# Four convolution taps of each tile's third block moved behind the products on the turned tile

## The chip, the cores and the metric

The kernel runs on the 8 NeuronCores of one Trainium2 chip. Each core computes one of the 8 images of the batch, with the same program and no traffic between cores. The metric is the device time of the slowest core, in microseconds.

## What is computed

Two layers on x of shape (8, 64, 64, 384), each behind a group norm and each added to its input. The first is a Mamba-2 style mixer, the second a ratio of box sums.

```python
# layer 0 on xf = group_norm(x), L = 4096 tokens
zxbcdt = xf @ W_in                       # z (768), xBC (800), dt (12)
dt  = softplus(dt + dt_bias)
xBC = silu(depthwise_conv_3x3(xBC) + b_conv)
x_inner, B_state, C_state = split(xBC)   # 12 heads x 64, 16, 16
y, _ = ssd_minimal_discrete(x_inner * dt[..., None], -exp(A_log) * dt, B_state, C_state, 64)
y = y + x_inner * D_param
y = layer_norm(y) * gamma + beta
x = x + (y * silu(z)) @ W_out
# layer 1 on g = group_norm(x): box sums over 5 columns of the image and 20 channels
x = x + box(box(g) ** 2) / (box(box(g * g)) * norm)
```

## The kernel before

An image of 64 x 64 positions is cut into 8 tiles (`TILES`) of 8 image rows, 512 positions (`TT`). A tile is worked off in 4 blocks (`SUBS`) of 128 tokens, which are also the chunks of the scan. `walk_scan` runs over tiles `t` and blocks `i`, and each engine has a function `slot(t, u, i, ...)` that lists what it does in one block. The order on an engine is the order in which its `slot` writes it; engines wait for each other through counting semaphores only. With i = 2 the third block is meant, with i = 3 the fourth.

While the scan works on tile t, the same blocks prepare tile t+1. Its 768 channels are six chunks of 128. ScalarE stores a projected chunk into `conv_in` and makes the product with the first of nine taps, VectorE adds the other eight (`conv`, L1117, with the operation in L1130: `conv_in` times a weight, plus `conv_out`, all in SBUF), and ScalarE applies the SiLU. VectorE takes the chunks as three pairs of 16 taps. Which taps stand where is written out in the table `CONV_PARTS`: a row for each block, and in it four parts of (pair, from, to). `left` is the number of tiles still to come; the last tile has no next one and so no taps.

In a block the engines do this:

- TensorE turns the block's tokens (L697 to L702, into the PSUM tensor `turned`; semaphore `x_transposed`), makes the decay sums of three groups of four heads (L724, from `a_tri`), projects a z part (L567) or the output (L580) and the next tile (L528, L545), then turns `bc_scaled` (L732). For L732 it waits for `x_transposed_read`, which VectorE signals with `x_dt`. Behind it stand the turning of the last block's y (L589), the direct part (L670), the part of the state (L675), the mixed products (L682), which read `mix` and `x_dt`, and the state's product (L762).
- VectorE, in the order of its `slot` (L1251): the output's addition, `conv_part(0)`, the three products `bc_m`, `bc_scaled`, `x_dt` that read `turned` and one SBUF tensor each (L1277 to L1281), `conv_part(1)`, the three products `mix` times `bc_m` (L1293), `conv_part(2)`, in the third block `x_lo` (L1094, behind ScalarE's `x_hi`), `gained` (L1304, behind TensorE's L762) and `state` (L1308), in the third block `conv_part(3)` here, else before `gained`, and the statistics of y (L1316 to L1324). In the fourth block the first part is `bc_conv`, nine taps on a smaller tensor (L1146, L1149).
- GpSimd: six selects that make `a_tri` (L436; they read `a_hi` or `a_lo`), two as soon as TensorE's first decay sum is done and four behind them, with the two small steps of the layer norm's root between (L408, L410, behind VectorE's `ln_vm`); in odd blocks `xz_lo` (L423); at the end the gate product (L418, `gate` times `y_affine`), behind ScalarE's `y_affine`. Both of these read two SBUF tensors.
- ScalarE: exponentials of the decay sums into `mix`, `y`, `cs` (behind L732), `state_diag`, then with the SiLU table the gates, `y_affine`, in the third block `x_hi`, stores of `conv_in`, and the SiLUs of the next tile's chunks (`SILUS`: 2 and 3 in the third block, the small one, 4 and 5 in the fourth). The next block begins with a table load for the exponential, and in a first block `cz`.

Of the kernel before, what the change touches and what calls it, by code (L numbers as in the profile page):

```python
# [61 lines left out]
TPP = 2 * (TAPS - 1)  # L62
# [6 lines left out]
CONV_PARTS = [  # L69
    [[], [(0, 0, 4)], [(0, 4, 10)], [(0, 10, 14)]],  # L70
    [[(0, 14, TPP), (1, 0, 3)], [(1, 3, 6)], [(1, 6, 10)], [(1, 10, 12)]],
    [[(1, 12, TPP)], [(2, 0, 2)], [(2, 2, 7)], [(2, 7, 10)]],
    [[(BCP, 0, TAPS)], [(2, 10, 13)], [(2, 13, TPP)], []],
]
SILUS = [(), (0, 1), (2, 3), (BC, 4, 5)]
# [1362 lines left out]
```

How the kernel before makes its waits and increments, by code:

```python
        @block.sync  # L345
# [15 lines left out]
            def slot(t, u, i, first=False, top=False, left=0):
                if i % 2 == 1:
                    h = i // 2
                    e.wait_ge(out_added, START + t * 4 + h * 2)
                    e.dma_start(xres[:], A["x"][t, :, :, h * HALF:(h + 1) * HALF]).then_inc(residual_loaded[h], 16)
            walk_scan(slot)
            e.wait_ge(y_summed, START + NSUB)
            for name in GN_CONSTS:
                e.dma_start(bufs[name], A[name]).then_inc(gn_consts_loaded, 16)
            e.wait_ge(out_added, START + 4 * TILES)
            for name in L1_CONSTS:
                e.dma_start(bufs[name], A[name]).then_inc(bands_loaded, 16)
            for t in range(TILES):
                for i in range(SUBS):
                    e.wait_ge(l1_out, START + t * SUBS + i + 1)
                    e.dma_start(A["out"][t, i * P:(i + 1) * P], out_b[:, i]).then_inc(out_stored[i], 16)
            for i in range(SUBS):
                e.wait_ge(out_stored[i], START + 16 * TILES)
# [1 line left out]
        @block.gpsimd  # L386
# [5 lines left out]
            e.memset(bc_in[:], 0.0)  # L392
            e.memset(state_diag[:], 0.0)
            e.memset(state[:], 0.0).then_inc(buffers_cleared, 1)
            e.memset(minus_half[:], -0.5).then_inc(minus_half_set, 1)
            e.memset(tiny[:], TINY).then_inc(tiny_set, 1)
            e.wait_ge(minus_half_set, 1)
            def root(n):
# [4 lines left out]
            def ln_root(sp):  # L404
                e.wait_ge(y_var, sp + 1)
                e.wait_ge(y_normed, START + sp)
```

## Time and profile before

| | |
|---|---|
| median of 3 runs | 918.56 us (918.45 to 936.22) |
| the profiled execution | 919.42 us |
| its span, slowest core | 917.7 us (all cores 913.2 to 917.7) |
| mean granted clock of the cores | 0.961 to 0.966 |
| busy: PE, PEld | 811.7 us (88%), 699.4 us (76%) |
| busy: DVE | 717.6 us (78%) |
| busy: ACT | 556.9 us (61%) |
| busy: POOL | 382.8 us (42%) |
| chain that ended last | PE 75%, DVE 14%, all others 3% or less |

PE is TensorE's matmuls, PEld its weight loads, DVE VectorE, ACT ScalarE, POOL GpSimd. The span runs from the first to the last instruction of the slowest core; the rest of the execution's time lies around it. A tile takes about 83 us. Tile 2, on which most rows below lie, has its third block from 318.2 to 335.1 us and its fourth from there to 358.9.

### The profile page before, as it was taken

How to read it: one execution, taken by the hardware profiler on the slowest of the kernel's cores; microseconds unless marked ns; L12 is line 12 of the kernel's file. 1: busy time of each engine (PE TensorE's matmuls, PEld its weight loads, DVE VectorE, ACT ScalarE, POOL GpSimd, SP SyncE). 2: the span in 40 equal slices, each digit the busy share in tenths (PEclk: the TensorE clock that was granted, in tenths of full speed). 3: DMA queues.
4: the chain of work that ended last, by engine and by line, in shares of the span. 5: the costliest groups of instructions: out<-in, count | busy, mean ns of one | idle time of the engine just before them, and what ended most of it. 6: DMA issues, size and time to landing. Idle time of an engine off the chain costs nothing.

```text
span 917.7 us, 15114 instructions; the slowest of 8 cores (913.2 to 917.7 us)
## 1 busy us (share of the span) xinstructions
PE 811.7 (88%) x5690; PEld 699.4 (76%) x5690; DVE 717.6 (78%) x1128; ACT 556.9 (61%) x1080; POOL 382.8 (42%) x397
## 2 busy tenths in 40 slices
PE   0394398999999999999999999999999898699996
PEld 0242286888888888878888888888778787599995
DVE  4689889979779897989788798979884431378996
ACT  0145547685765766576766766675755653178885
POOL 2109226245434443443453355344434521046655
PEclk9998599999999999999999999999999998699998
DMA  8700000000000000000000000000000000001111
GB/s 252 219 1 0 1 1 1 1 19 1 18 1 19 1 19 18 2 18 1 19 1 18 1 19 17 2 19 1 18 1 19 16 2 23 16 35 62 61 53 69
DMA packets 17911, 24.42 MB, mean 27 GB/s; under 512 B 2832, under 2 KB 14128, under 8 KB 17584
## 3 DMA queue, kind: packets, MB, share of 16 engines
q1 hardware_dynamic: 17840, 23.46, 8.2%
q8 instruction: 46, 0.75, 0.4%
q14 instruction: 25, 0.20, 0.1%
HBM read 17.16 MB, written 6.29 MB: 26 GB/s over the span
## 4 chain that ended last, share of the span: by engine, by line
PE 75%; DVE 14%; SPq 3%; ACT 3%; issue 3%; DMA 1%; POOL 1%; DVEq 0%; POOLq 0%; ACTq 0%
PE proj L580 12%; PE proj L567 10%; PE proj L528 9%; PE y_sums L682 8%; DVE conv_out L1130 7%; PE turned L803 5%; PE y_sums L670 4%; PE y_sums L675 4%; PE ring L724 4%; PE ring L813 3%; PE y_sums L813 2%; PE turned L589 2%; PE turned L697 2%; PE ring L762 2%; SPq L360 2%
## 5 line engine op out<-in xcount | busy, mean ns | idle before, releaser
L1130 DVE SCALAR_TENSOR_TENSOR conv_out<-conv_in,w_conv,conv_out 128x512 f32<-128x512 f32 x368 | 303.1, 885 | 0.0
L436 POOL TENSOR_SCALAR_AFFINE_SELECT a_tri<-a_hi 128x512 fp32r<-128x512 f32 x96 | 74.2, 773 | 177.7 <-PE ring L724 177.7
L418 POOL TENSOR_TENSOR gate<-gate,y_affine 128x768 f32<-128x768 f32 x32 | 77.2, 2413 | 129.1 <-ACT y_affine L843 129.1
L580 PE MATMUL proj<-gate,w_out 128*128 128x256 f32 x540 | 127.2, 386 | 0.0
L580 PEld LDWEIGHTS proj<-gate,w_out 128*128 128x128 f32 x540 | 101.4, 192 | 13.5
L682 PEld LDWEIGHTS y_sums<-x_dt,mix 128*128 128x128 f32 x768 | 98.2, 192 | 10.0
L682 PE MATMUL y_sums<-x_dt,mix 128*128 128x64 f32 x768 | 95.9, 268 | 0.0
L1304 DVE TENSOR_TENSOR gained<-ring,pair_mask 96x256 f32<-96x256 f32 x32 | 13.4, 418 | 103.1 <-PE ring L762 103.1
L843 ACT ACT_TABLE_LOAD x66 | 84.7, 1283 | 2.5 <-PEq L1430 1.3
L436 POOL TENSOR_SCALAR_AFFINE_SELECT a_tri<-a_lo 128x512 fp32r<-128x512 f32 x96 | 80.9, 843 | 0.0
L843 ACT ACTIVATE gate<-proj 128x512 f32<-128x512 f32 x48 | 28.4, 592 | 82.4 <-PE proj L567 82.4
L843 ACT ACTIVATE mix<-ring 128x512 f32<-128x512 f32 x96 | 53.8, 592 | 32.7 <-PE ring L724 32.7
L843 ACT ACTIVATE y_affine<-turned,chan 128x128 f32<-128x128 f32 x192 | 70.2, 463 | 1.0 <-PE turned L589 1.0
L1293 DVE TENSOR_TENSOR mix<-mix,bc_m 128x512 f32<-128x512 f32 x96 | 66.1, 740 | 5.1 <-ACT mix L843 5.0
L724 PE MATMUL ring<-a_tri,after_r 128*128 128x512 f32 x192 | 59.5, 419 | 8.4 <-ACT mix L843 5.5
L423 POOL TENSOR_TENSOR xz_lo<-xb,xz_hi 128x768 fp32r<-128x768 f32 x15 | 29.5, 1965 | 83.6 <-ACT xz_hi L843 83.6
L843 ACT ACTIVATE cs<-ring 96x256 f32<-96x256 f32 x32 | 12.2, 381 | 78.2 <-PE ring L732 78.2
L567 PE MATMUL proj<-xz_hi,w_z_hi 128*128 128x256 f32 x288 | 54.0, 296 | 0.0
L803 PE MATMUL turned<-xres,conv_out 128*128 128x128 f32 x384 | 50.2, 282 | 0.4 <-ACT conv_out L843 0.4
L843 ACT ACTIVATE conv_out<-proj 128x384 f32<-128x384 f32 x86 | 36.3, 493 | 22.2 <-PE proj L794 22.2
L567 PE MATMUL proj<-xz_hi,w_z_lo 128*128 128x256 f32 x288 | 49.7, 280 | 0.0
L567 PE MATMUL proj<-xz_lo,w_z_hi 128*128 128x256 f32 x288 | 49.6, 280 | 0.0
(172 smaller groups left out, 1817.9 us busy)
## 6 DMA issues: line engine op xcount, KB each, us to landing
xb<-in_x SPq DMA_DIRECT2D x8, 768.0 KB, 13.5
xres<-in_x SPq DMA_DIRECT2D x16, 384.0 KB, 3.5
out<-gate SPq DMA_DIRECT2D x32, 192.0 KB, 1.9
gate<-in_w_xbc SPq DMA_DIRECT2D x1, 1152.0 KB, 11.4
w_out<-in_w_out SPq DMA_DIRECT2D x1, 1152.0 KB, 10.6
x_dt<-in_w_z SPq DMA_DIRECT2D x2, 384.0 KB, 6.9
y<-in_w_z SPq DMA_DIRECT2D x1, 384.0 KB, 8.3
xres<-in_band_c SPq DMA_DIRECT2D x1, 220.5 KB, 2.7
```

What stands on the lines that cost most here:

```text
L418: e.tensor_tensor(v, v, y_affine[:], ALU.mult).then_inc(rows_gated, 1)
L436: e.affine_select(a_tri[:, n % 2, part].rearrange("p (h l) -> p h l", h=HG), a.unsqueeze(2).to_broadcast([P, HG, P]), pattern=[[0, HG], [1 ...
L528: mm = e.matmul(proj[0][:], w[:, k, c * P:(c + 1) * P], x[:, k], start=(n == 0 and k == 0), stop=(n == len(parts) - 1 and k == KC - 1))
L567: mm = e.matmul(proj[1][:, c * HALF:(c + 1) * HALF], w[:, k, (2 * q + c) * P:(2 * q + c + 1) * P], x[:, k], start=(n == 0 and k == 0), sto ...
L580: mm = e.matmul(proj[1][:, n * HALF:(n + 1) * HALF], w_out[:, k, m * P:(m + 1) * P], gate[:, h, k], start=(k == 0), stop=(k == ZC - 1))
L682: return e.matmul(y_sums[:, h // (HEADS // 2), at:at + HD], mix[:, h // HG, (h % HG) * P:(h % HG + 1) * P], x_dt[:, i % 2, h * HD:(h + 1) ...
L724: mm = e.matmul(ring[j % 2], after_r[:], a_tri[:, (s * NG + j) % 2, part], start=(part == 0), stop=(part == 1))
L803: mm = e.matmul(turned[:, n, k * P:(k + 1) * P], src[:, i % 2, k * P:(k + 1) * P], band, start=True, stop=True)
L813: mm = e.matmul(l1_sums(i)[:, n, BAND_LO[k]:BAND_HI[k]], src[:, i % 2, k * P:(k + 1) * P], band_c[:, k, 0:BAND_HI[k] - BAND_LO[k]], start= ...
L843: return e.activation(out, in_, func, **kw)
L1130: e.scalar_tensor_tensor(out=acc, in0=conv_in[:, c, dy:ROWS + dy, dx:dx + W], scalar=w_conv[:, c, tap:tap + 1], in1=acc, op0=ALU.mult, op1 ...
L1293: e.tensor_tensor(v, v, bc_m[:].unsqueeze(1).to_broadcast([P, HG, P]), ALU.mult).then_inc(mix_ready, 1)
```

## The change

In the row of `CONV_PARTS` for the third block, the four taps 12 to 15 of pair 1 leave part 0, which is then empty, and stand first in part 1. The table is read on VectorE alone. TensorE's, ScalarE's, GpSimd's and SyncE's instructions and their order are the same as before, and so are all semaphores; a later tap still waits for the earlier one of its chunk.

```diff
 CONV_PARTS = [
     [[], [(0, 0, 4)], [(0, 4, 10)], [(0, 10, 14)]],
     [[(0, 14, TPP), (1, 0, 3)], [(1, 3, 6)], [(1, 6, 10)], [(1, 10, 12)]],
-    [[(1, 12, TPP)], [(2, 0, 2)], [(2, 2, 7)], [(2, 7, 10)]],
+    [[], [(1, 12, TPP), (2, 0, 2)], [(2, 2, 7)], [(2, 7, 10)]],
     [[(BCP, 0, TAPS)], [(2, 10, 13)], [(2, 13, TPP)], []],
 ]
```

VectorE's rows in the third block of tile 1, with the piece of the difference; the rows of tiles 0 to 6 differ in the same way (`xb` and `stats` are the output's addition, `conv_out` the taps):

```order
 L1158 TENSOR_TENSOR xb<-proj1,xres 128x256 [waits residual_loaded1,out_projected]
 L1163 BN_STATS stats<-xb 128x6 [waits out_added]
+L1277 TENSOR_TENSOR bc_m<-turned,upto 128x128 [waits x_transposed]
+L1278 TENSOR_TENSOR bc_scaled<-turned,to_from 128x384
+L1281 TENSOR_TENSOR x_dt<-turned,dt 128x768
 L1130 SCALAR_TENSOR_TENSOR conv_out<-conv_in,w_conv,conv_out 128x512 [waits conv_tap] x4
-L1277 TENSOR_TENSOR bc_m<-turned,upto 128x128 [waits x_transposed]
-L1278 TENSOR_TENSOR bc_scaled<-turned,to_from 128x384
-L1281 TENSOR_TENSOR x_dt<-turned,dt 128x768
 L1130 SCALAR_TENSOR_TENSOR conv_out<-conv_in,w_conv,conv_out 128x512 [waits conv_first_tap] x2
 L1293 TENSOR_TENSOR mix<-mix,bc_m 128x512 [waits decay_exps_ready,x_transposed_read]
```

The three products moved ahead of the four taps, so that six taps now lie between `x_dt` and `mix` where two did. What stands behind, up to the fourth block's products, is as before; these are VectorE's rows of the changed kernel there, from the end of a third block on:

```order
L1304 TENSOR_TENSOR gained<-ring,pair_mask 96x256
L1308 SCALAR_TENSOR_TENSOR state<-state,e_all,gained 96x128 x2
L1130 SCALAR_TENSOR_TENSOR conv_out<-conv_in,w_conv,conv_out 128x512 x3
L1316 BN_STATS ln_st<-y_sums 128x6 x2
L1319 BN_AGGR ln_mv<-ln_st 128x2
L1323 TENSOR_SCALAR ln_vm<-ln_mv 128x1
L1324 TENSOR_SCALAR ln_vm<-ln_mv 128x1
L1146 TENSOR_SCALAR bc_acc<-bc_in,w_conv 128x128
L1149 SCALAR_TENSOR_TENSOR bc_acc<-bc_in,w_conv,bc_acc 128x128 x8
L1277 TENSOR_TENSOR bc_m<-turned,upto 128x128
L1278 TENSOR_TENSOR bc_scaled<-turned,to_from 128x384
L1281 TENSOR_TENSOR x_dt<-turned,dt 128x768
```

Nothing moved among these; they queue behind whatever the third block's taps take.

## Rows read from the trace of the kernel before

**Rows 1.** Waits of TensorE, whole span: us in total, times, longest.

```profile
PE ring L732 <- DVE x_dt L1281: 7.9, 7, 1.2
```

**Rows 2.** Time line, TensorE, third block of tile 2: start, us, engine, line, operation.

```profile
319.13 0.46 PE L702 MATMUL turned<-cz,bc 32*128 32x128 f32 x2
...
324.42 0.51 PE L567 MATMUL proj<-xz_hi,w_z_lo 128*128 128x256 f32 x3
326.10 0.42 PE L732 MATMUL ring<-ident,bc_scaled 128*96 128x128 f32 x2 [1.16 <-DVE x_dt L1281]
```

**Rows 3.** Chain that ended last, tile 2: start, us, what.

```profile
323.40 1.12 DVE conv_out L1130
...
329.81 0.84 PE y_sums L682 x8
...
347.55 0.22 PE ring L732 x2
```

**Rows 4.** Time line, VectorE, third block of tile 2 to the fourth's products.

```profile
321.42 3.10 DVE L1130 SCALAR_TENSOR_TENSOR conv_out<-conv_in,w_conv,conv_out 128x512 f32<-128x512 f32 x4
324.44 0.28 DVE L1277 TENSOR_TENSOR bc_m<-turned,upto 128x128 f32<-128x128 f32 x1
...
327.31 1.88 DVE L1293 TENSOR_TENSOR mix<-mix,bc_m 128x512 f32<-128x512 f32 x3
329.12 3.39 DVE L1130 SCALAR_TENSOR_TENSOR conv_out<-conv_in,w_conv,conv_out 128x512 f32<-128x512 f32 x5
333.60 2.22 DVE L1094 TENSOR_TENSOR x_lo<-xb,x_hi 128x1536 fp32r<-128x1536 f32 x1 [1.10 <-ACT x_hi L843]
335.75 0.41 DVE L1304 TENSOR_TENSOR gained<-ring,pair_mask 96x256 f32<-96x256 f32 x1
...
336.72 2.07 DVE L1130 SCALAR_TENSOR_TENSOR conv_out<-conv_in,w_conv,conv_out 128x512 f32<-128x512 f32 x3
...
345.55 0.95 DVE L1281 TENSOR_TENSOR x_dt<-turned,dt 128x768 f32<-128x768 f32 x1
```

**Rows 5.** Time line, GpSimd, third block of tile 2 and the fourth's beginning.

```profile
320.34 0.64 POOL L436 TENSOR_SCALAR_AFFINE_SELECT a_tri<-a_hi 128x512 fp32r<-128x512 f32 x1 [4.49 <-PE ring L724]
...
322.81 1.16 POOL L436 TENSOR_SCALAR_AFFINE_SELECT a_tri<-a_hi 128x512 fp32r<-128x512 f32 x1
...
324.96 0.63 POOL L436 TENSOR_SCALAR_AFFINE_SELECT a_tri<-a_hi 128x512 fp32r<-128x512 f32 x1
...
332.28 1.94 POOL L418 TENSOR_TENSOR gate<-gate,y_affine 128x768 f32<-128x768 f32 x1 [6.09 <-ACT y_affine L843]
339.43 0.64 POOL L436 TENSOR_SCALAR_AFFINE_SELECT a_tri<-a_hi 128x512 fp32r<-128x512 f32 x1 [5.22 <-PE ring L724]
```

**Rows 6.** Time lines, GpSimd's gate product beside VectorE's taps, tiles 0 and 2.

```profile
148.05 1.80 POOL L418 TENSOR_TENSOR gate<-gate,y_affine 128x768 f32<-128x768 f32 x1 [1.76 <-ACT y_affine L843]
148.08 2.32 DVE L1130 SCALAR_TENSOR_TENSOR conv_out<-conv_in,w_conv,conv_out 128x512 f32<-128x512 f32 x1
...
290.10 4.54 POOL L418 TENSOR_TENSOR gate<-gate,y_affine 128x768 f32<-128x768 f32 x1 [6.10 <-ACT y_affine L843]
286.28 6.70 DVE L1130 SCALAR_TENSOR_TENSOR conv_out<-conv_in,w_conv,conv_out 128x512 f32<-128x512 f32 x10
```

**Rows 7.** Time lines, first block of tile 2: GpSimd's first select, VectorE's taps.

```profile
278.30 0.64 POOL L436 TENSOR_SCALAR_AFFINE_SELECT a_tri<-a_hi 128x512 fp32r<-128x512 f32 x1 [5.76 <-PE ring L724]
280.54 4.01 DVE L1130 SCALAR_TENSOR_TENSOR conv_out<-conv_in,w_conv,conv_out 128x512 f32<-128x512 f32 x4
```

**Rows 8.** `x_lo` by its line: shortest, median and longest in ns.

```profile
L1094 DVE TENSOR_TENSOR x_lo<-xb,x_hi x7: 1759/2221/2229, 48.3 to 583.2; 128x1536 fp32r<-128x1536 f32 x7
```

**Rows 9.** Time line, VectorE, third block of tile 6.

```profile
667.92 0.42 DVE L1304 TENSOR_TENSOR gained<-ring,pair_mask 96x256 f32<-96x256 f32 x1 [2.68 <-PE ring L762]
```

**Rows 10.** Time lines, end of tile 2: VectorE's last taps, ScalarE's SiLUs and `cz`.

```profile
351.66 2.33 DVE L1130 SCALAR_TENSOR_TENSOR conv_out<-conv_in,w_conv,conv_out 128x512 f32<-128x512 f32 x3
354.84 1.32 ACT L843 ACTIVATE conv_out<-conv_out,b_conv 128x512 f32<-128x512 f32 x2
...
359.36 0.28 ACT L843 ACTIVATE cz<-ring 128x128 f32<-128x128 f32 x1 [1.69 <-PE ring L554]
```

## The prediction

> **What bounds the kernel now.** The page comes first: TensorE is busy for 88% of the span and leads the chain that ended last, VectorE is at 78%. A mean over stages does not say where the 12% lie, so the next view is the list of waits [rows 1]: TensorE stood seven times before L732, 7.9 us in all, for `x_dt`, the last of VectorE's three products on the turned tile. The time line of TensorE at one of them [rows 2], in the third block of tile 2, shows the pattern: the turned tile is complete at 319.13 + 0.46 = 319.59, the last z matmul ends at 324.94, and the next matmul starts at 326.10, after 1.16 us idle. Six of the seven waits are this one, in tiles 1 to 6 (6 x 1.16 = 7.0 of the 7.9); the seventh, 0.9 us, is in the second block of tile 0, which the change does not touch. The third block of tile 0 has none, and tile 7 has no such taps.
>
> The time line of VectorE in the same stretch [rows 4] says why `x_dt` is late: `conv_part(0)`, four taps from 321.42, stands before the products and takes 3.02 us up to where the first product starts (324.44). Nothing is idle there. VectorE is idle only later, 1.10 us before `x_lo` at 333.60, where it waits for ScalarE's `x_hi`. The chain [rows 3] gives the two places where TensorE next needs VectorE: the mixed products at 329.81, which read `mix`, and L732 of the fourth block at 347.55, which needs that block's `x_dt` (345.55 + 0.95 = 346.50, so 1.0 us early, less 0.06 for the hand-over as at 326.04 to 326.10).
>
> **What the change moves.** No instruction is added or removed, on any engine; in seven third blocks four taps go behind three products. The taps are needed by the SiLUs of channels 2 and 3, which ScalarE does behind `x_hi` (over by 333.6, or 332.4 with a TensorE that is 1.16 ahead); the taps end by 327, so those SiLUs cost nothing. The three products start at 321.42 instead of 324.44, and `x_dt` ends at 323.02. TensorE goes through at 324.94. **First term: -1.16 us in each of tiles 1 to 6, 7.0 us in all.**
>
> If nothing else changed length, six taps would now lie between `x_dt` and `mix` instead of two, VectorE's sum up to `mix` would be the same, and `mix` would still start at 327.31 (three in 1.88 us, so the first is ready at about 327.99), 0.66 us ahead of the mixed products (329.81 - 1.16 = 328.65). The rest of VectorE's block would gain from the idle 1.10.
>
> But GpSimd's work does not move with the taps. Ten taps with nothing beside them take 6.70 us [rows 6], 0.66 from one to the next and 0.73 for one alone; four would take 0.73 + 3 x 0.66 = 2.72. In the third block they take 3.10, one being held for 0.38 by a select of `a_tri` (the 1.12 of [rows 3]), and the selects beside taps take 1.16 where those beside the products, which read PSUM, take 0.63 [rows 5]. Now the taps come where the selects are. The first block shows that very order, products and then four taps [rows 7]: 4.01 us, all four held, 1.29 us together. From GpSimd's first select to the first tap are 2.24 us there (278.30 to 280.54) and 2.60 here (320.34 to 322.94), so GpSimd is 0.36 further on and one select is past: I take three held taps, 1.14 us against 0.38 before. `mix` starts 0.76 later, its first third is ready at 328.75, and TensorE waits 0.1 to 0.3 us; I take 0.2. Bounds of this term: no tap held more than now, 0; all four, +0.15 more.
>
> Next on VectorE's queue are five taps, `x_lo`, and `gained`. GpSimd's gate product follows ScalarE's `y_affine`, which follows L732, so it comes 1.16 earlier, at 331.12. There it used to start as the last of the five taps ended (332.28), and only `x_lo` felt it: 2.22 us where the fastest `x_lo` takes 1.76 [rows 8], so 0.46. Now it falls among the taps (329.86, 330.52, 331.19, ...). What that costs is shown twice [rows 6], and the two disagree: at 148.05, 0.03 us before a tap started, the gate product ran in 1.80 and the tap took 2.32, 1.58 too much; at 290.10, 0.15 before the next tap, it stood behind all taps that were queued (4.54 us) and delayed none. Here it comes 0.07 before a tap, nearer to the first. So VectorE loses 1.58, wins the idle before `x_lo` (1.10, and 0.08 by which one operation starts before the last has ended) and the 0.46. `gained` then starts 0.76 + 1.58 - 1.18 - 0.46 = 0.70 late. Behind it three taps (336.72) ran free before; GpSimd's two selects of the fourth block, which follow TensorE, came at 339.43 and now come 1.0 earlier, at 338.4, inside the taps that have moved to 337.4 to 339.5. One more tap is held: +0.38.
>
> So the fourth block's `x_dt` ends 1.08 later, at 347.58, and TensorE, which would be there at 346.55, starts L732 at 347.64 against 347.55. **Second term: the 1.16 us come back as a wait in the fourth block, and 0.1 us with them, in tiles 1 to 5: +0.1 x 5 = +0.5 against before.** Bounds: with the gate product behind the taps `x_dt` is 0.4 to 0.8 late, and a tile wins 0.6 to 0.2; with one held tap more it loses 0.5.
>
> Tile 6 has no `x_lo`, and VectorE is idle 2.68 us before `gained` [rows 9]. There 0.76 + 1.58 fit in, and the tile keeps 1.16 - 0.2 = 1.0. Tile 0 has no wait to lose: 0.
>
> A further cost may come in the fourth block: GpSimd's `xz_lo` falls beside `mix` and the gate product beside the last three taps; if both hold VectorE, those taps end 3.7 late, at 357.7. The SiLUs behind them [rows 10] start at 354.84, 0.85 after the last tap has ended (351.66 + 2.33), and ScalarE is idle 1.69 before `cz`: 2.5 us late cost nothing; beyond that `cz`, behind a table load, is late, and TensorE waits about 0.25. As likely as not, 0 to +1.3, so +0.6.
>
> **Sum.** 919.42 (the profiled execution's own time) + 0.5 - 1.0 + 0.6 = 919.5. That execution is 0.86 above the median of the runs, 918.56; from the median, 918.66, so I say 918.6. A measurement of this kernel tells about 2% from no change, 18 us, so none of this can be called faster or slower.
>
> **The page that bears on it.** The row to weigh is the held tap and the held select (1.12 for 0.73, 1.16 for 0.63) [rows 3, 5]. The Trainium skill, page "SBUF — State Buffer", section "SBUF: two separate sides", says that VectorE's operations with two SBUF inputs and GpSimd's that read SBUF exclude each other, that whichever starts first keeps the port for the whole instruction, and that the other is blocked fully. The trace agrees with it at the taps and at 148.05, but not at 290.10, where taps issued after the gate product went ahead of it. By the rule the gate product always holds one tap, which gives the sum above; by the row of 290.10 a tile would win 0.2 to 0.6.
>
> **Rivals.**
> *The gate product stands behind the taps*, as at 290.10, in tiles 1 to 5. For it: 0.07 us ahead of a tap lies between the two cases. Then 5 x 0.4 + 1.0 = 3.0 won: 915.6 (914.6 to 916.6).
> *The whole wait goes.* VectorE has work to spare elsewhere and GpSimd's collisions cost what they cost now, with no carry to the fourth block: 918.56 - 7.0 = 911.6. Against it: the first block, which holds all four taps each time, and the slack of only 1.0 us at 347.55.
> *Slower.* In the fourth block of tiles 1 to 5 one more tap or `mix` is held than I counted. It decides from `x_dt` there being over 1.1 us late; each 0.38 then lies on the path whole, and with the late SiLUs at full price: 918.6 + 5 x 0.38 + 0.6 = 921.1.
>
> **How the numbers follow.** The wait passes to the fourth block, 918.6: 0.55 (its own range 917.3 to 920). Gate product behind the taps, 915.6: 0.2. The whole wait goes, 911.6: 0.1. Slower, 921.1: 0.13. Anything else: 0.02. The range, 914.4 to 920.9, takes in the first two and the near part of the last. No case reaches 2% on either side: faster 0.01, within 2% 0.98, slower 0.01.
>
> **What would show it.** In the list of waits: `x_dt` before L732 is still there about six times and near 1 us, but at times of fourth blocks. In VectorE's time line of a third block: `x_dt` ends 1.6 us after its first product starts; three of the four moved taps at 1.12; no idle before `x_lo`, whose length falls from 2.22 to 1.8; one of the next five taps at 2.3. If GpSimd's gate product takes 4 us instead, the second case holds. If L732 has no wait in either block, the third; then my count of held taps was wrong. If the SiLUs of channels 4 and 5 end after 358.9, the last term was not small.

## The result, and the profile after

| | before | after |
|---|---|---|
| median of the runs | 918.59 us (8 runs, lowest 917.58) | 915.59 us (8 runs, lowest 915.24) |
| after / before | | 0.997, 95% interval 0.9959 to 0.9981 |
| span, slowest core | 917.7 us | 913.9 us |
| busy: PE, DVE | 811.7, 717.6 us | 812.8, 735.5 us |

The changed kernel is 3.0 us faster: the interval leaves out 1, though the gain is far from 2%. The forecast was 918.6, no gain. Some executions of any kernel fall into a slower state (two of the eight before, one after); the medians below and all ratios are of the others, here 918.51 and 915.51. The page after (its busy line, the chain's shares, the row of the taps):

```profile
PE 812.8 (89%) x5690; PEld 698.5 (76%) x5690; DVE 735.5 (80%) x1128; ACT 557.4 (61%) x1080; POOL 387.8 (42%) x397
...
PE 63%; DVE 25%; issue 3%; SPq 3%; ACT 3%; DMA 1%; POOL 1%; DVEq 0%; POOLq 0%; ACTq 0%
...
L1130 DVE SCALAR_TENSOR_TENSOR conv_out<-conv_in,w_conv,conv_out 128x512 f32<-128x512 f32 x368 | 324.6, 945 | 0.0
```

The same instructions take VectorE 17.9 us more (735.5 against 717.6): that is time in which it was held, most of it in the taps (885 ns of mean before, 945 after). Its share of the chain went from 14% to 25%. The list of TensorE's waits, whole span (us in total, times, longest):

```profile
PE y_sums L682 <- DVE mix L1293: 2.1, 6, 0.4
...
PE ring L732 <- DVE x_dt L1281: 0.9, 1, 0.9
```

Of the seven waits of [rows 1] only the one of tile 0 is left; six small ones for `mix` are new, one in each third block of tiles 1 to 6. TensorE's time line in tile 2, to be read against [rows 2]:

```profile
323.24 0.51 PE L567 MATMUL proj<-xz_hi,w_z_lo 128*128 128x256 f32 x3
323.60 0.38 PE L732 MATMUL ring<-ident,bc_scaled 128*96 128x128 f32 x2
...
327.62 1.10 PE L682 MATMUL y_sums<-x_dt,mix 128*128 128x64 f32 x8 [0.36 <-DVE mix L1293]
...
340.29 5.34 PE L580 MATMUL proj<-gate,w_out 128*128 128x256 f32 x24
345.75 0.42 PE L732 MATMUL ring<-ident,bc_scaled 128*96 128x128 f32 x2
```

The same time line before, at the mixed products and at the fourth block's L732:

```profile
329.64 1.00 PE L682 MATMUL y_sums<-x_dt,mix 128*128 128x64 f32 x8
...
347.39 0.38 PE L732 MATMUL ring<-ident,bc_scaled 128*96 128x128 f32 x2
```

L732 now starts 0.36 us behind the last three z matmuls' start (323.24 to 323.60), where it took 1.68 (324.42 to 326.10, [rows 2]): 1.32 won. The times from one block's L732 to the next one's show where it goes. Each is the difference of two such starts in TensorE's time line; tiles 1 to 5 agree within 0.04 us:

| from L732 of block | before | after |
|---|---|---|
| 1 to 2 | 23.38 | 23.38 |
| 2 to 3 | 19.49 | 18.17 |
| 3 to 4 | 21.30 | 22.14 |
| 4 to the next tile's 1 | 19.01 | 19.04 |
| a tile | 83.18 | 82.73 |

Of the 0.84 that come back between third and fourth block, 0.57 are at the mixed products (from L732 to the L567 behind the first of them, 4.36 before, 4.93 after) and 0.28 at the fourth block's L732 (behind the start of L580 by 5.18 before, 5.46 after). A tile wins 1.32 - 0.57 - 0.28 - 0.03 = 0.44; five win 2.2, tile 6 wins 0.72 and tile 0 0.17, in all 3.1. From the first L732 of tile 1 to that of tile 6 are 415.8 to 415.9 us on each of the eight cores before, and 413.5 to 413.7 after: these 2.3 us are the change's own. The two spans differ by more, 3.8, mostly as this core's first L732 also stands 0.55 earlier.

VectorE's time line, tile 2, against [rows 4], and GpSimd's, against [rows 5]:

```profile
320.24 0.27 DVE L1277 TENSOR_TENSOR bc_m<-turned,upto 128x128 f32<-128x128 f32 x1
...
321.76 5.20 DVE L1130 SCALAR_TENSOR_TENSOR conv_out<-conv_in,w_conv,conv_out 128x512 f32<-128x512 f32 x6
326.88 1.89 DVE L1293 TENSOR_TENSOR mix<-mix,bc_m 128x512 f32<-128x512 f32 x3
328.69 4.97 DVE L1130 SCALAR_TENSOR_TENSOR conv_out<-conv_in,w_conv,conv_out 128x512 f32<-128x512 f32 x5
333.58 1.74 DVE L1094 TENSOR_TENSOR x_lo<-xb,x_hi 128x1536 fp32r<-128x1536 f32 x1
335.25 0.41 DVE L1304 TENSOR_TENSOR gained<-ring,pair_mask 96x256 f32<-96x256 f32 x1
...
336.23 2.07 DVE L1130 SCALAR_TENSOR_TENSOR conv_out<-conv_in,w_conv,conv_out 128x512 f32<-128x512 f32 x3
...
339.65 0.28 DVE L1146 TENSOR_SCALAR bc_acc<-bc_in,w_conv 128x128 f32<-128x128 f32 x1
...
344.75 0.95 DVE L1281 TENSOR_TENSOR x_dt<-turned,dt 128x768 f32<-128x768 f32 x1
```

```profile
322.30 1.09 POOL L436 TENSOR_SCALAR_AFFINE_SELECT a_tri<-a_hi 128x512 fp32r<-128x512 f32 x1
323.35 1.08 POOL L436 TENSOR_SCALAR_AFFINE_SELECT a_tri<-a_lo 128x512 fp32r<-128x512 f32 x1
329.72 2.06 POOL L418 TENSOR_TENSOR gate<-gate,y_affine 128x768 f32<-128x768 f32 x1 [5.29 <-ACT y_affine L843]
337.50 1.30 POOL L436 TENSOR_SCALAR_AFFINE_SELECT a_tri<-a_hi 128x512 fp32r<-128x512 f32 x1 [5.71 <-PE ring L724]
```

This core is 1.18 us further on than the one of before when its third block begins (323.24 against 324.42), so 1.18 is taken off rows of before. By that, `mix` comes 0.75 late (326.88 against 327.31 - 1.18), `gained` 0.68 (335.25 against 334.57), and then the delay shrinks: the fourth block's `x_dt` is 0.38 late (344.75 against 345.55 - 1.18). The first three of the six taps before `mix` are held (5.20 us for six), the gate product holds one of five (4.97 against 3.39), the idle time before `x_lo` is gone, and `x_lo` takes 1.74. But the select at 337.50 takes 1.30 and the three taps beside it 2.07, as when free: it stood behind the tap. And L1146 takes 0.28, where before, in VectorE's time line, it took 0.60:

```profile
340.14 0.60 DVE L1146 TENSOR_SCALAR bc_acc<-bc_in,w_conv 128x128 f32<-128x128 f32 x1
```

The chain (start, us, what) runs over VectorE from the third block's products to the fourth's; its last rows in tile 2:

```profile
344.83 0.88 DVE x_dt L1281
345.71 0.04 issue
345.75 0.42 PE ring L732 x2
```

ScalarE at the end of tile 2, against [rows 10]: the SiLUs of channels 4 and 5 now wait for the taps, and `cz` is as far behind L732 as before (12.01 us against 11.97):

```profile
354.70 1.33 ACT L843 ACTIVATE conv_out<-conv_out,b_conv 128x512 f32<-128x512 f32 x2 [1.35 <-DVE conv_out L1130]
...
357.76 0.28 ACT L843 ACTIVATE cz<-ring 128x128 f32<-128x128 f32 x1 [0.21 <-PE ring L554]
```

What makes these taps late stands in VectorE's and GpSimd's time lines. The last of the fourth block's three taps is held by the gate product (3.81 us for three), where in [rows 10] they took 2.33:

```profile
350.86 3.81 DVE L1130 SCALAR_TENSOR_TENSOR conv_out<-conv_in,w_conv,conv_out 128x512 f32<-128x512 f32 x3
...
352.30 1.82 POOL L418 TENSOR_TENSOR gate<-gate,y_affine 128x768 f32<-128x768 f32 x1 [1.14 <-ACT y_affine L843]
```

### The profile page after: what moved, and what is told of

The parts are those of the page before. It is cut to its first block, busy times and chain, and to the rows that moved or that the text cites. A ratio compares the mean times of both kernels' runs of the same rounds, so it can differ in the third digit from the quotient of the medians.

```text
span 913.9 us, 15114 instructions; the slowest of 8 cores (910.7 to 913.9 us)
## 1 busy us (share of the span) xinstructions
PE 812.8 (89%) x5690; PEld 698.5 (76%) x5690; DVE 735.5 (80%) x1128; ACT 557.4 (61%) x1080; POOL 387.8 (42%) x397
## 4 chain that ended last, share of the span: by engine, by line
PE 63%; DVE 25%; issue 3%; SPq 3%; ACT 3%; DMA 1%; POOL 1%; DVEq 0%; POOLq 0%; ACTq 0%
DVE conv_out L1130 12%; PE proj L580 10%; PE proj L528 8%; PE proj L567 8%; PE y_sums L682 7%; PE turned L803 5%; PE y_sums L670 3%; PE y_sums L675 3%; PE ring L724 3%; PE ring L813 3%; DVE bc_acc L1149 3%; PE y_sums L813 2%; PE turned L589 2%; PE turned L697 2%; SPq L360 2%
## 5 line engine op out<-in xcount | busy, mean ns | idle before, releaser
L1130 DVE SCALAR_TENSOR_TENSOR conv_out<-conv_in,w_conv,conv_out 128x512 f32<-128x512 f32 x368 | 324.6, 945 | 0.0
L436 POOL TENSOR_SCALAR_AFFINE_SELECT a_tri<-a_hi 128x512 fp32r<-128x512 f32 x96 | 77.0, 802 | 180.0 <-PE ring L724 180.0
L418 POOL TENSOR_TENSOR gate<-gate,y_affine 128x768 f32<-128x768 f32 x32 | 79.3, 2477 | 120.4 <-ACT y_affine L843 120.4
L580 PE MATMUL proj<-gate,w_out 128*128 128x256 f32 x540 | 127.2, 386 | 0.0
L580 PEld LDWEIGHTS proj<-gate,w_out 128*128 128x128 f32 x540 | 101.4, 192 | 13.5
L724 PE MATMUL ring<-a_tri,after_r 128*128 128x512 f32 x192 | 59.4, 419 | 8.4 <-ACT mix L843 5.5
L423 POOL TENSOR_TENSOR xz_lo<-xb,xz_hi 128x768 fp32r<-128x768 f32 x15 | 33.2, 2210 | 79.0 <-ACT xz_hi L843 79.0
L567 PE MATMUL proj<-xz_hi,w_z_hi 128*128 128x256 f32 x288 | 54.1, 296 | 0.0
L567 PE MATMUL proj<-xz_hi,w_z_lo 128*128 128x256 f32 x288 | 49.7, 280 | 0.0
L567 PE MATMUL proj<-xz_lo,w_z_hi 128*128 128x256 f32 x288 | 49.6, 280 | 0.0
```

The source lines that it names most:

```text
L418: e.tensor_tensor(v, v, y_affine[:], ALU.mult).then_inc(rows_gated, 1)
L436: e.affine_select(a_tri[:, n % 2, part].rearrange("p (h l) -> p h l", h=HG), a.unsqueeze(2).to_broadcast([P, HG, P]), pattern=[[0, HG], [1 ...
L567: mm = e.matmul(proj[1][:, c * HALF:(c + 1) * HALF], w[:, k, (2 * q + c) * P:(2 * q + c + 1) * P], x[:, k], start=(n == 0 and k == 0), sto ...
L580: mm = e.matmul(proj[1][:, n * HALF:(n + 1) * HALF], w_out[:, k, m * P:(m + 1) * P], gate[:, h, k], start=(k == 0), stop=(k == ZC - 1))
L724: mm = e.matmul(ring[j % 2], after_r[:], a_tri[:, (s * NG + j) % 2, part], start=(part == 0), stop=(part == 1))
L1130: e.scalar_tensor_tensor(out=acc, in0=conv_in[:, c, dy:ROWS + dy, dx:dx + W], scalar=w_conv[:, c, tap:tap + 1], in1=acc, op0=ALU.mult, op1 ...
```

## The experiments

The theory after the result: the wait before L732 is gone whole; what comes back are VectorE's holds by GpSimd, those by selects ahead of `mix` and that by the gate product behind it. The rival: VectorE has simply too much work between the two products, wherever the holds are. The changed kernel is the base of each run but e7 and e8, which start from the kernel before. Tile times below are the differences of L732's starts in a first block, tiles 1 to 5, on the slowest core.

**Fewer taps behind the products (e1).**

```diff
-    [[], [(1, 12, TPP), (2, 0, 2)], [(2, 2, 7)], [(2, 7, 10)]],
+    [[(1, 12, 14)], [(1, 14, TPP), (2, 0, 2)], [(2, 2, 7)], [(2, 7, 10)]],
```

> Only two of the four taps move: two stay ahead of the products, two stand behind them. Theory A (a tap that reads two SBUF tensors and a GpSimd operation hold each other, and the wait of the changed kernel in the fourth block is VectorE's own sum of work and holds): with two taps ahead x_dt of the third block ends about 6.1 us after gained, TensorE is there at 6.7, so that wait stays away; the selects meet fewer taps (one or two held instead of three), so mix is ready in time and the fourth block's x_dt comes about 0.6 us earlier than in the changed kernel. Per tile 1.1 us won against the kernel before, in all 6 to 7 us: 911.8. Theory B (GpSimd plays no part, the moved taps simply lie between x_dt and mix): the sum up to mix is the same for any split, so the wait in the fourth block stays and the time is that of the changed kernel, 915.6.

911.39 us, ratio 0.9918 (0.9902 to 0.9933), beside 918.37 for the kernel before in the same session. Theory A had it, 911.8, and theory B falls. A tile takes 82.11. The four taps before `mix` take 3.27 here, 0.55 more than four free ones (2.72), where the six after are held by 1.14:

```profile
322.07 0.95 DVE L1281 TENSOR_TENSOR x_dt<-turned,dt 128x768 f32<-128x768 f32 x1
322.94 3.27 DVE L1130 SCALAR_TENSOR_TENSOR conv_out<-conv_in,w_conv,conv_out 128x512 f32<-128x512 f32 x4
```

No wait for `mix` is left in the list of waits, and L732 of the third block still waits for nothing (18.18 from second to third); from third to fourth a tile takes 21.52, 0.22 more than before, since L732 of the fourth block still comes late (5.43 behind the start of L580, for 5.18). Two taps would have been enough to clear the third block's wait.

**Relief further back (e2).** Two taps, one of each part behind `mix`, leave the third block and go to the fourth.

```diff
-    [[], [(1, 12, TPP), (2, 0, 2)], [(2, 2, 7)], [(2, 7, 10)]],
-    [[(BCP, 0, TAPS)], [(2, 10, 13)], [(2, 13, TPP)], []],
+    [[], [(1, 12, TPP), (2, 0, 2)], [(2, 2, 6)], [(2, 6, 8)]],
+    [[(BCP, 0, TAPS)], [(2, 8, 12)], [(2, 12, TPP)], []],
```

> The changed kernel with two later taps of the third block (one of part 2, one of part 3) handed to the fourth block, behind its products. Theory A, and any theory in which the wait in the fourth block is VectorE's sum: two taps fewer, 1.3 us, ahead of the fourth block's x_dt, which then comes before TensorE asks for it; that wait (and the 0.2 us by which L732 is longer behind a wait) is gone, the wait for mix of 0.4 us in the third block stays. A tile takes 82.2 us instead of 82.7: 912.7. Rival C (the wait in the fourth block comes from GpSimd's or ScalarE's work being late, not from VectorE's queue): nothing changes, 915.6.

915.09 us, 0.9965 (0.9951 to 0.9978): the expected 912.7 did not come. A tile does fall to 82.42, 0.3 less than after, where 82.2 was expected: the fourth block's wait is gone (21.87 from third to fourth), the 0.57 at `mix` stay. But tile 6's fourth block takes 18.74 to the next L732 on the slowest core, where after it is 16.05. Its rows, of ScalarE, then of TensorE, then most of the block as one window (length, busy times of PE, PEld, DVE, ACT and POOL, PEclk, DMA share, GB/s):

```profile
683.75 1.33 ACT L843 ACTIVATE conv_out<-conv_out,b_conv 128x512 f32<-128x512 f32 x2 [2.18 <-DVE conv_out L1130]
```

```profile
685.14 0.42 PE L554 MATMUL ring<-bc,c_sel 32*32 32x128 f32 x8 [0.83 <-ACT conv_out L843]
```

```profile
675.50:694.50 19.00, 17.07 (x119) 14.61 (x118) 15.18 (x27) 12.02 (x25) 8.87 (x10) 0.91 0.07 22
```

The SiLUs wait 2.18 for the late taps and TensorE 0.83 for the SiLUs. On six other cores the block takes 17.2 (on core 0 with a granted clock of 1.00), so the wait is worth 1.2. On the slowest core the granted clock of the block is 0.91 where after it is 1.00 (so a part of it ran at 1.2 GHz and not 2.4), which goes with the other 1.5 us. This is the late-SiLU term of the forecast, found in a kernel with later taps than the change has.

**The gate product small (e3)**, on 1 of 128 tokens of one block in four, so that most of the gating of each second block is left out.

```diff
-                v = gate[:, h, :, (i % 2) * P:(i % 2 + 1) * P]
-                e.tensor_tensor(v, v, y_affine[:], ALU.mult).then_inc(rows_gated, 1)
+                n = 1 if i == 1 else P
+                v = gate[:, h, :, (i % 2) * P:(i % 2) * P + n]
+                e.tensor_tensor(v, v, y_affine[:, :, 0:n], ALU.mult).then_inc(rows_gated, 1)
```

> The changed kernel, with GpSimd's gate product in the third block done for one of 128 tokens (this leaves out most of the gating of each second block's tokens). Theory A: the tap of 2.3 us falls to 0.74 to 0.9, VectorE is 1.5 us earlier at x_lo and gained, the fourth block's x_dt comes in time: a tile takes 82.2 us, 912.7 in all, with the wait for mix of 0.4 us left. Theory B (GpSimd does not hold VectorE): 915.6 and a tap of 2.3 us still there.

911.74 us, 0.9923 (0.9905 to 0.9941). Theory A expected 82.2 a tile and 912.7. A tile takes 82.42: third to fourth block 21.86, the 0.28 at the fourth block's L732 are gone and the 0.57 at `mix` remain. That is 1.6 in five tiles; 0.7 are tile 0, and another 1.7 are tile 6 (79.46 for 81.17), whose block from third to fourth L732 takes 21.86 where it is 23.57 after. The window of that block in the profile after has a granted clock of 0.93:

```profile
654.54:678.12 23.58, 21.40 (x139) 18.16 (x138) 23.19 (x41) 11.94 (x23) 7.50 (x10) 0.93 0.03 9
```

It was 0.93 in the kernel before as well (22.99). On the slowest cores of e3, e5, e10 and e12 the block is 1.7 shorter, on those of e1 and e4 it is not; so differences of whole kernels hold this 1.7 or not, and the tile times of tiles 1 to 5 are the cleaner measure. Such a stretch can also be made up for elsewhere. On this core of e3 tile 7 now has one, from third to fourth L732 (22.95 for 21.27, clock 0.93 for 1.00), and what stands behind tile 7's last L732 takes 159.5 us for 161.5: 1.7 lost and 2.0 won.

**The four late selects of a third block small (e4)**, for one head of four. Three quarters of two decay masks are left out.

```diff
-                        mask_decays((s + 1) * NG + j)
+                        mask_decays((s + 1) * NG + j, 1 if i == 2 else HG)
```

> The changed kernel, with the last four of GpSimd's six selects in the third block done for one head of four (this leaves out three quarters of two decay masks). Theory A: the three moved taps of 1.12 us fall to 0.74 to 0.9, mix starts 0.6 to 0.8 us earlier, the wait for mix is gone and the one in the fourth block too or nearly: a tile takes 81.8 us, 910.6 in all. Theory B: the taps stay at 1.12 and the time at 915.6.

909.24 us, 0.9895 (0.9874 to 0.9916), where theory A had 910.6 and 81.8 a tile. A tile takes 81.82, both waits are gone:

```profile
320.05 4.14 DVE L1130 SCALAR_TENSOR_TENSOR conv_out<-conv_in,w_conv,conv_out 128x512 f32<-128x512 f32 x6
```

Six taps in 4.14 us against 5.20. With VectorE's own work unchanged and the holds before `mix` taken away, no wait is left; `x_dt` of the fourth block is in time too. So the work alone, without the holds, is not too much, and the rival falls in that form. What counts is the sum of work and holds: e1 and e5 take work away instead, and win as well.

**The same selects small in the kernel before (e7).** The control: if such selects cost what they hold anywhere, before must win as much.

> The kernel before the change, with the last four of six selects in the third block done for one head of four (three quarters of two decay masks left out). Theory A: only one tap is held there, by 0.38 us, and it lies ahead of x_dt: the wait falls from 1.16 to about 0.8 us in six tiles, 2.3 us in all: 916.3; the same removal won 6 us on the changed kernel. Theory B (selects and taps have nothing to do with each other): 918.6.

915.29 us, 0.9966 (0.9953 to 0.9979): 3.1 us, where 2.3 were expected and where it is 6.3 on the changed kernel. In tiles 1 to 5 alone it is 1.7 against 4.5 us. The third block is 0.33 shorter (19.16), the one held tap of [rows 3]. The changed order has put more taps beside the selects.

**Two of the four taps ahead, into the second block (e5).**

```diff
-    [[(0, 14, TPP), (1, 0, 3)], [(1, 3, 6)], [(1, 6, 10)], [(1, 10, 12)]],
-    [[], [(1, 12, TPP), (2, 0, 2)], [(2, 2, 7)], [(2, 7, 10)]],
+    [[(0, 14, TPP), (1, 0, 3)], [(1, 3, 6)], [(1, 6, 10)], [(1, 10, 14)]],
+    [[], [(1, 14, TPP), (2, 0, 2)], [(2, 2, 7)], [(2, 7, 10)]],
```

> The changed kernel, but two of the four taps go back into the second block, ahead of the place where VectorE is idle 4.0 us for the state's product; the other two stand behind the third block's products. Theory A (VectorE's own sum from the third block's products to the fourth's, with its holds, is what gives the gain back): 1.3 us less work between the two places, so neither mix nor the fourth block's x_dt is waited for; a tile takes the 81.8 us of the run with small selects: 8 us won in all, 910.4. Rival C (GpSimd's or ScalarE's work is late instead): the time of the changed kernel, 915.6. What could spoil it: the two taps are held in the second block by its gate product (1.6 us) and make gained late there; there is room for 4.0 - 1.3 - 1.6 = 1.1 us.

910.83 us, 0.9918 (0.9904 to 0.9931), as theory A had it (910.4). A tile takes 81.83, as with the small selects of e4, and this kernel leaves nothing out. With the other two also put ahead of the products (e6, `[[(1, 14, TPP)], [(2, 0, 2)], ...]`):

> Two taps go to the second block and the other two stay ahead of the third block's products. x_dt ends about 6.1 us after gained, TensorE needs it at 6.7: no wait. VectorE has the same sum as in the run before, but the selects now meet the two taps of pair 2 and mix instead. Theory A: 81.8 to 82.0 us a tile, 910.4 to 911.2; if the order within the block matters beyond the sum, it differs from the run before by more than 1 us.

912.07 us, 0.9928 (0.9914 to 0.9941): 1.2 more than e5, with the same tile time and an interval that overlaps, so the two are not told apart.

**The kernel before with the fourth block's first two selects small (e8)** (`mask_decays(s * NG + 2, 1 if i == 3 else HG)`).

> The kernel before, with the first two selects of each fourth block made for one head of four; this leaves a part of the computation out. It asks what one held small operation at the start of the fourth block is worth. Before, the last of these selects holds bc_acc of L1146 at 0.60 us where it takes 0.28 when free. Theory A (each of GpSimd's selects that lies beside VectorE's two-input operations is paid for once, where it comes): L1146 falls from 0.60 to 0.28, the fourth block's x_dt ends 0.3 earlier, and the time stays at the 918.6 of before, since TensorE does not wait there. Theory B (the length of L1146 has nothing to do with the select): it stays at 0.60.

918.15 us in one run, a tile 83.18 as before. L1146, by its line (count, busy, mean ns):

```profile
L1146 DVE TENSOR_SCALAR bc_acc<-bc_in,w_conv 128x128 f32<-128x128 f32 x8 | 2.2, 277 | 0.0
```

Before it is 554. So a select held it, 0.28 us a tile in the mean; after, the selects come 1 us earlier and are over when it starts. That is the gain that the forecast left out.

**Moving the gate product against the taps (e9, e10)**, by a small memset on GpSimd ahead of it, of another length in each tile.

```diff
+                delay = (0, 20, 70, 120, 180, 240, 300)[t] if i == 1 and t < 7 else 0
+                if delay:
+                    e.memset(spare[:, 0:delay], 0.0)
```

> The changed kernel with a memset of growing size ahead of GpSimd's gate product in the third block: 20, 70, 120, 180, 240 and 300 columns in tiles 1 to 6 (0.05 to 0.3 us). In the changed kernel the product starts 0.28 before the next tap and holds it (2.3 us). Theory E (what decides is where in a tap's run it arrives): for starts 0.12 to 0.16 before a tap, as in the first blocks, the product stands behind all queued taps and takes 3 us or more; on either side it holds a tap. So two or so of the six tiles show the long product. Theory F (it depends on the block, not on the arrival): every tile holds a tap, as without the memset.

913.68 us. The rows of GpSimd in tiles 1, 3 and 5, core 0 (here line 422 is the gate product):

```profile
246.29 1.99 POOL L422 TENSOR_TENSOR gate<-gate,y_affine 128x768 f32<-128x768 f32 x1
...
411.81 1.90 POOL L422 TENSOR_TENSOR gate<-gate,y_affine 128x768 f32<-128x768 f32 x1
...
577.35 5.44 POOL L422 TENSOR_TENSOR gate<-gate,y_affine 128x768 f32<-128x768 f32 x1
```

It came 0.21, 0.17, 0.12 and 0.07 us ahead of a tap in tiles 1 to 4 and held it each time (2.33 for 0.74). At 0.02 ahead (tile 5) it stood behind three taps and `x_lo`, and at 0.03 behind a tap's start (tile 6) behind three taps; all eight cores agree. Both theories missed: leads of 0.12 and 0.17 held, where theory E has its range for standing behind (0.12 to 0.16), and theory F has no place for tiles 5 and 6. With longer memsets (e10, 360 to 660 columns):

> The changed kernel with GpSimd's gate product of each third block later still: a memset of 0, 360, 420, 480, 540, 600 and 660 columns ahead of it in tiles 0 to 6, about 0.001 us a column, so that the product comes 0.65, 0.59, 0.54, 0.48, 0.42 and 0.37 us before the next tap in tiles 1 to 6. Theory A (a product that comes within a short time of a tap's start, ahead of it or behind it, stands behind all taps that are queued, at all other times it holds the next tap): in tiles 2 to 5 it takes 1.9 to 2.5 us and one tap or x_lo is held at 2.3 or more. Theory B (a product that comes while the queue is deep always stands behind all): 3.5 us or more in every tile and no tap is held. Time 915 to 918 by both.

912.73 us in one run, below what either theory had. The gate product stood behind all the taps and `x_lo`, 5.14 to 5.34 us in tiles 1 to 5, and then held `state`. In tile 3, GpSimd's rows and then VectorE's:

```profile
411.03 0.50 POOL L420 MEMSET spare<- 128x480 f32 x1 [5.30 <-ACT y_affine L847]
411.49 5.24 POOL L422 TENSOR_TENSOR gate<-gate,y_affine 128x768 f32<-128x768 f32 x1
```

```profile
409.99 3.39 DVE L1134 SCALAR_TENSOR_TENSOR conv_out<-conv_in,w_conv,conv_out 128x512 f32<-128x512 f32 x5
413.30 1.75 DVE L1098 TENSOR_TENSOR x_lo<-xb,x_hi 128x1536 fp32r<-128x1536 f32 x1
414.97 0.41 DVE L1308 TENSOR_TENSOR gained<-ring,pair_mask 96x256 f32<-96x256 f32 x1
415.42 1.73 DVE L1312 SCALAR_TENSOR_TENSOR state<-state,e_all,gained 96x128 f32<-96x128 f32 x2
```

Theory A missed and theory B has the rows: 0.4 to 0.6 us ahead of the next tap is no place where it holds, in tiles 1 to 5. Yet in tile 0 of the same core, where no memset stands, it came 0.58 ahead and held the tap (2.32). The price is plain, though: VectorE pays 1.12 at `state` (1.73 for 0.61) in place of 1.58 at a tap, a tile takes 82.39 and not 82.73, 1.7 us in five of them. The other 1.1 of the 2.8 go with tile 6's block named above.

**The tile that lost in e5 (e12, e13).** Tile 0 took 80.5 there and 78.0 after, since its second block has two taps more before `gained`: TensorE's wait before L724 was 2.3, not 1.0. So tile 0 gets a table of its own, that of the changed kernel.

```diff
-                        for pair, lo, hi in CONV_PARTS[i][n]:
+                        for pair, lo, hi in (CONV_PARTS if t else CONV_PARTS_0)[i][n]:
```

> The changed kernel with two more taps of the third block moved ahead into the second block, as in the earlier run e5, but with the changed kernel's own places in tile 0, where those two taps made gained of the second block late (TensorE's wait before L724 2.3 us against 1.0, and a longer stretch at the granted clock's lower level). Theory A (the losses are local): tile 0 takes 78.0 us instead of 80.5, the others stay at 81.83, total 910.85 - 2.45 = 908.4. Theory B (a stretch at the lower level that is avoided in one place comes back in a later one): 910 to 911.

908.70 us, 0.9891 (0.9874 to 0.9907), tile 0 at 78.03, the others at 81.83: as theory A had it (908.4). This version beats both kernels, before by 9.7 us and after by 6.8. Two further taps of tile 0 taken out from before that `gained`:

> As e12, but in tile 0 the last two taps of the second block also go, to ahead of the third block's products, so that gained of the second block comes 1.3 us earlier and TensorE's wait of 1.0 before L724 goes. Theory A: tile 0 takes 76.4 to 77.0, total 906.8 to 907.5. Theory B (the clock's stretch moves on): 908.4 or more.

907.65 us, 0.9887 (0.9868 to 0.9905); its runs lie between 906.95 and 909.50, so it is not told apart from the last, and it falls between the two theories. Tile 0 falls to 76.92, as theory A had it: from second to third block 2.65 are won, and 1.54 lost in the next, which has a wait of 1.0 for `mix`. Tile 7 is longer, and what stands behind its last L732 is shorter. The windows from the second to the third L732 of tile 0, from the first to the second of tile 7, and from the last L732 to the end, in e13 and then in e12, each on its slowest core:

```profile
140.19:156.65 16.46, 15.86 (x128) 12.82 (x129) 16.36 (x24) 14.58 (x28) 10.40 (x13) 1.00 0.01 1
...
686.51:709.43 22.92, 21.09 (x138) 18.23 (x137) 8.03 (x16) 10.71 (x21) 9.12 (x11) 0.93 0.00 1
...
746.33:905.93 159.60, 136.93 (x1135) 133.94 (x1133) 107.66 (x86) 98.66 (x211) 70.24 (x69) 0.93 0.13 46
```

```profile
139.94:159.05 19.11, 17.52 (x128) 13.42 (x128) 18.93 (x27) 14.68 (x28) 11.06 (x13) 0.91 0.01 1
...
687.33:708.60 21.27, 19.44 (x138) 17.07 (x137) 8.03 (x16) 10.71 (x21) 9.12 (x11) 1.00 0.00 1
...
745.56:907.10 161.54, 139.18 (x1135) 136.03 (x1133) 107.67 (x86) 98.66 (x211) 70.24 (x69) 0.90 0.13 45
```

The granted clock is full in tile 0's block now, and 0.93 in tile 7's, which takes 1.65 us more for the same 138 matmuls. Behind tile 7 it is 0.93 for 0.90, and the same 1135 matmuls take 1.94 us less. So the loss in tile 7 does not eat up tile 0's gain; on this core it is made good further on. In e13 all eight cores have such a stretch in tile 7, in e12 three. Whether tile 0's gain brings it is not shown: other kernels had such stretches in tile 6 or 7 too, on some cores.

**The forecast's missing hold (e14).** VectorE's last three taps later, by a memset on VectorE (`(0, 0, 40, 100, 160, 240, 320, 0)[t]` columns), so that the fourth block's select comes well ahead of the third tap.

> The changed kernel with VectorE's last three taps of the third block later: a memset of 40, 100, 160, 240 and 320 columns ahead of them in tiles 2 to 6 (none in tiles 0 and 1). GpSimd's first select of the fourth block, which came 0.03 to 0.06 us ahead of the third tap and stood behind it, then comes 0.1 to 0.4 us ahead. Theory A (the forecast's price was right and only its event failed, a held tap costs 0.38 on the path): where the select holds the tap (1.12 instead of 0.74, the select 0.6 instead of 1.3), the fourth block's x_dt ends later by the memset and 0.38, and the time from L732 of the third block to that of the fourth, 22.14, grows by as much, 0.5 to 0.8 in all; where it does not hold it, by the memset alone. Theory B (what is lost at the taps is taken back further on, where GpSimd is then earlier): that time grows by the memset alone in all tiles. Time 916 to 919.

915.36 us in one run. The select came up to 0.18 ahead and never held the tap; here tile 5, GpSimd, then VectorE:

```profile
585.08 1.42 POOL L437 TENSOR_SCALAR_AFFINE_SELECT a_tri<-a_hi 128x512 fp32r<-128x512 f32 x1 [5.72 <-PE ring L725]
```

```profile
583.88 0.26 DVE L1315 MEMSET spare<- 128x240 f32 x1
584.06 1.94 DVE L1131 SCALAR_TENSOR_TENSOR conv_out<-conv_in,w_conv,conv_out 128x512 f32<-128x512 f32 x3
```

The event could not be brought about, so its price, 0.38, was not measured at this place and the two theories stand as they were. What was: `x_dt` came 0.13 later in tile 5, half of the memset's 0.26, as the tap behind it is 0.12 shorter (0.62); and the time from the third block's L732 to the fourth's grew from 22.14 to 22.27, by as much as `x_dt` was late. In this tile VectorE is on the path there, one for one.

## Why the prediction was wrong, point by point

- **First term, the removed wait: right, a little small.** All six waits went; the step gave 1.16 each, the starts of L732 show 1.32. The idle time counts from the end of the last z matmul; a matmul without a wait starts before that end (after: 323.60, the z matmuls end at 323.75), which is the other 0.16.
- **Three moved taps held, `mix` 0.76 late: right.** Measured 0.75.
- **The wait for `mix`, 0.2: mis-sized.** The list shows 0.36, the starts of the matmuls behind it 0.57. The forecast took TensorE's place from the chain, where the mixed products stand at 329.81; in the time line they start at 329.64. With that and the 1.32 TensorE is there at 328.32, and the forecast's own 328.75 for `mix` gives a wait of 0.43. A further part is probably the weight load: it also reads `mix` (it began 0.32 ahead of its matmul before, and together with it after).
- **The gate product holds one tap, the idle 1.10 and `x_lo`'s hold go, `gained` 0.70 late: right.** Measured 4.97 for five taps, 1.74 for `x_lo`, and 0.68. The first rival, the product behind the taps, did not happen in tiles 1 to 5. Its number, 915.6, is the measured one all the same: that is luck.
- **One more tap held by the fourth block's select, `x_dt` 1.08 late, so that the 1.16 come back: this is the step that failed.** The select stood behind the tap (1.30 and 2.07 in the rows above), which is 0.38 less, and moved off `bc_acc`'s first operation, 0.32 less, which the step had not looked for. Of 1.08 late, 0.38 was left, and the wait came back as 0.28 a tile. The list of waits does not show it, so by the forecast's own sign (no wait in either block) the third case, 911.6, would have been read from the list; it takes the starts of L732 to see it. This step also read the chain's 347.55 for L732, where the time line has 347.39: the slack for `x_dt` was 0.83 and not 1.0, and 1.08 late would have made a tile 0.25 longer, not 0.1.
- **Tile 6 keeps 1.0: too much, by the wait for `mix`**: 1.34 won before its third block's L732, and 0.58 and 0.03 lost behind it, leave 0.72 by unrounded starts.
- **Tile 0, 0: nearly.** It won 0.17 on the slowest cores.
- **Late SiLUs, +0.6: no.** The gate product held the last tap (3.81 us for three) and ScalarE waited 1.35, but the taps ended 1.9 late (354.67, and 353.99 - 1.18), inside the 2.5 that the forecast gave as free, and TensorE lost nothing. The place is not far from its limit: in e2 a wait of ScalarE of 1.81 cost nothing in tiles 1 to 5, and one of 2.18 in tile 6 gave TensorE a wait of 0.83.

So, instead of +0.1 a tile, -1.32 + 0.57 + 0.28 + 0.03 = -0.44. In the forecast's own sum (-1.16 + 0.2 + 1.06 = +0.1) the failed step alone is 0.78 of the difference of 0.54; the larger worth of the removed wait adds 0.16 to it, and 0.37 at `mix` and 0.03 behind the fourth block's L732 take away.

On the page that was weighed, "SBUF — State Buffer" of the Trainium skill, section "SBUF: two separate sides": whichever starts first keeps the port for the whole instruction. The holds of 2.33 us agree with it. The rows at 577.35, 411.49 and 337.50 do not, if an instruction starts where the profile has it start: there it began 0.02, 0.48 and 0.06 ahead of a tap, and up to four later instructions of VectorE that read two SBUF tensors went ahead of it. The forecast priced the second case, a GpSimd instruction that stands behind, at the gate product alone; it should have priced it at the select too.

**Left open:** what decides between the two. The lead to the next tap alone does not: 0.12 and 0.17 held in the sweep, 0.15 stood behind in a first block of before ([rows 6], 290.10); the select at up to 0.18 stood behind, and the product at 0.21 held. At 0.58 one of e10's products held and another stood behind, and at 352.30 in a fourth block after, the product began 0.01 behind a tap's start and that tap was held.

## What to carry to other kernels

When an edit takes a wait off one engine, price the next place where that engine reads the same producer with the holds at their new times, the ones that vanish as well as the ones that come: here both signs were 0.3 to 0.4 us and together decided the result. Move the fewest instructions that clear the wait (two taps here, not four, cleared the third block's), and look at the first and last round apart, since their slack is another. Read where an engine stands from the starts in its time line: the idle times here were 0.16 and 0.21 short of what the waits were worth (1.16 for 1.32, 0.36 for 0.57), and the chain had two starts 0.16 to 0.17 late.

## What the runs showed of the hardware that was not expected

- Making a GpSimd product later by 0.4 to 0.7 us made each tile 0.34 us faster, since it then stood behind VectorE's whole queue (5.24 us for 1.8 of work) and held a shorter operation at the end.
- Which of the two goes first, GpSimd's gate product or VectorE's taps, repeats on all eight cores in tiles 1 to 6 of e9, though leads of 0.02 and 0.07 us go opposite ways.
- VectorE was held 17.9 us longer over a run that is 3.0 us shorter.
- A stretch at a lower granted clock, 1.7 us a block (0.93 for 1.00), is there in one variant of the kernel and not in the next, at the same place with the same 138 matmuls; no run here shows what places it. Where tile 7 had one, what stood behind it could be 1.9 us shorter (clock 0.93 for 0.90), so a block's loss or gain of this kind need not reach the total.
